# Seven of sixteen chunks of edges: gathered and turned again in layer 1 instead of stored in layer 0

## The diff under test

`KEPT` lists the chunks that are still stored in layer 0 and loaded in layer 1: 0, 1 and every even one. The other seven (3, 5, ... 15) are not stored. In layer 1 GpSimd gathers their 7x32 pieces from `adj` again, ScalarE masks them (now without the count of edges), and VectorE turns them, eight transposes a chunk, during the tiles of the chunk before. The turned blocks go into the same ring of five slots, and the loads skip them. `PASSES` is the order in which chunks are gathered over both layers (16 and then 7).

```diff
--- before.py
+++ after.py
@@ -59,6 +59,8 @@
 SUBS = CT // SBT
 NSUB = T // SBT
 PIECES = HALVES * BK * BK
+KEPT = [0, 1] + list(range(2, NG * COLS, 2))
+PASSES = list(range(NG * COLS)) + [c for c in range(NG * COLS) if c not in KEPT]
 NA = 6
 ER = 5
 RING = 4
@@ -184,8 +186,8 @@
             return [(b, slice(b * BP, (b + 1) * BP)) for b in range(BK)]
 
         def piece(n):
-            g, r = n // (COLS * PIECES), n % (COLS * PIECES)
-            c, r = r // PIECES, r % PIECES
+            g, c = divmod(PASSES[n // PIECES], COLS)
+            r = n % PIECES
             h, k, a = r // (BK * BK), r // BK % BK, r % BK
             return g, c, h, k, a
 
@@ -203,19 +205,23 @@
             act.wait_ge(adj_in_loaded[n % NA], 16 * (n // NA + 1))
             if n >= PIECES and k == 0 and a == 0:
                 act.wait_ge(turned, turn_number(n // PIECES - 1, h, SUBS - 1))
+            counted = cnt[g % 2][:, a, 2 * k + h, c:c + 1] if n < NG * COLS * PIECES else None
             nc.scalar.activation(pack_bytes[h][:, k, a], adj_in[n % NA],
                                  ACT.Sigmoid, bias=half_step[:, 0:1], scale=STEEP,
-                                 accum_out=cnt[g % 2][:, a, 2 * k + h, c:c + 1]).then_inc(masked, 1)
-
-        def turn_number(chunk, h, s):
-            return chunk * HALVES * SUBS + h * SUBS + s + 1
-
-        def turn_edges(dve, chunk, h, s):
-            block = chunk * SUBS + s
+                                 accum_out=counted).then_inc(masked, 1)
+
+        def turn_number(turn, h, s):
+            return turn * HALVES * SUBS + h * SUBS + s + 1
+
+        def stores_into(slot, below):
+            return len([b for b in range(slot, below, ER) if b // SUBS in KEPT])
+
+        def turn_edges(dve, turn, h, s):
+            block = PASSES[turn] * SUBS + s
             if s == 0:
-                dve.wait_ge(masked, chunk * PIECES + (h + 1) * BK * BK)
-            if block >= ER and h == 0:
-                dve.wait_ge(edges_stored[block % ER], 16 * (block // ER))
+                dve.wait_ge(masked, turn * PIECES + (h + 1) * BK * BK)
+            if turn < NG * COLS and h == 0 and stores_into(block % ER, block) > 0:
+                dve.wait_ge(edges_stored[block % ER], 16 * stores_into(block % ER, block))
             nc.vector.transpose(edge_words[:, block % ER, h],
                                 pack_words[h][:, s * SBT:(s + 1) * SBT])\
                 .then_inc(turned, 1)
@@ -963,7 +969,7 @@
                 load_r(sp, r_loaded, 0)
                 for chunk in range(1, NG * COLS + 1):
                     for i in range(PIECES):
-                        if i in (4, 7, 10, 13):
+                        if i in (4, 7, 10, 13) and chunk - 1 in KEPT:
                             store_block((chunk - 1) * SUBS + (i - 4) // 3)
                         if chunk == 1 and i == 14:
                             load_r(sp, r_loaded, 1)
@@ -977,7 +983,7 @@
                 store_out(NG - 1)
                 sp.wait_ge(stored, 16 * NG)
                 for i in range(ER):
-                    sp.wait_ge(edges_stored[i], 16 * len(range(i, NG * NSUB, ER)))
+                    sp.wait_ge(edges_stored[i], 16 * stores_into(i, NG * NSUB))
 
             def scalar_rows(act):
                 def elu(g):
@@ -1143,6 +1149,8 @@
 
             def sync_rows(sp):
                 def load_block(block):
+                    if block // SUBS not in KEPT:
+                        return
                     if block >= ER:
                         sp.wait_ge(formed, (block - ER + 1) * SBT)
                     sp.dma_start(edge_blocks[:, block % ER], edgesT[block]).then_inc(edges_loaded[block % ER], 16)
@@ -1173,7 +1181,8 @@
                 sp.wait_ge(stored, 16 * BK * NG)
 
             def scalar_rows(act):
-                pass
+                for n in range(NG * COLS * PIECES, len(PASSES) * PIECES):
+                    mask_piece(act, n)
 
             def tensor_rows(pe):
                 for g in range(NG):
@@ -1215,6 +1224,9 @@
                                                               xr[:, cols], ALU.mult, ALU.add)
                     last.then_inc(acc_read, 1)
 
+                turn_at = {15: (0, 0), 17: (0, 1), 19: (0, 2), 24: (0, 3), 25: (1, 0), 27: (1, 1), 29: (1, 2), 31: (1, 3)}
+                turn_of = {PASSES[i]: i for i in range(NG * COLS, len(PASSES))}
+
                 fold(h_folded, 0)
                 dve.wait_ge(r_loaded[0], 16)
                 for g in range(NG):
@@ -1225,7 +1237,10 @@
                         m = g * T + j
                         if j % SBT == 0:
                             block = m // SBT
-                            dve.wait_ge(edges_loaded[block % ER], 16 * (block // ER + 1))
+                            if block // SUBS in KEPT:
+                                dve.wait_ge(edges_loaded[block % ER], 16 * stores_into(block % ER, block + 1))
+                            else:
+                                dve.wait_ge(turned, turn_number(turn_of[block // SUBS], HALVES - 1, block % SUBS))
                         if m >= RING:
                             dve.wait_ge(summed, m - RING + 1)
                         form_tile(g, j, wTs[m % RING]).then_inc(formed, 1)
@@ -1233,10 +1248,15 @@
                             fold(h_folded, j // (T // FOLDS) + 1)
                         if j == 3 and g >= 1:
                             finish(g - 1)
+                        if m // CT + 1 in turn_of and j % CT in turn_at:
+                            h, s = turn_at[j % CT]
+                            dve.wait_ge(formed, ((m // CT + 1) * SUBS + s - ER + 1) * SBT)
+                            turn_edges(dve, turn_of[m // CT + 1], h, s)
                 finish(NG - 1)
 
             def pool_rows(pool):
-                pass
+                for n in range(NG * COLS * PIECES, len(PASSES) * PIECES):
+                    load_piece(pool, n)
 
             return sync_rows, scalar_rows, tensor_rows, vector_rows, pool_rows
```

## What the kernel has to compute

```python
h = maximum(layernorm(x), 0)
# layer 0
h = h @ W
e = leaky_relu((h @ a_src)[:, None] + (h @ a_dst)[None, :], 0.2)
att = softmax(where(adj > 0, e, NEG), axis=1)
attention = where(att >= 1e-4, att, 0) * valid.sum(axis=1)[:, None]
x = x + elu(h + attention @ h)
# layer 1: new h = maximum(layernorm(x), 0), its own W and a
x = x + softmax(where(adj > 0, e, NEG), axis=1) @ (h @ W)
```

## Baseline

| | |
|---|---|
| time, median of 3 (lowest to highest) | 2171.67 us (2162.83 to 2172.93) |
| the profiled execution: time, span | 2169.75 us, 2167.9 us |
| busy share: PE, DVE, ACT, POOL | 90%, 75%, 38%, 29% |
| DMA: gathers (software queue), others (hardware queue) | 268.47 MB, 176.44 MB |
| HBM read, written | 365.04 MB, 79.82 MB |
| mean granted TensorE clock | 0.956 of full speed |

### Its profile

The page is one execution under the profiler, slowest core; times in us unless marked ns, Lnnn a source line. Parts: engine busy times, 40 slices in busy tenths (PEclk is TensorE's granted clock), DMA queues, the critical chain, the costliest instruction groups (busy, mean ns, idle before and its releaser), DMA issues. The chain is left out here.

```text
span 2167.9 us, 38155 instructions
## 1 busy us (share of the span) xinstructions
PE 1944.8 (90%) x16852; PEld 1931.1 (89%) x16852; DVE 1622.1 (75%) x1877; ACT 830.0 (38%) x1212; POOL 630.1 (29%) x523
## 2 busy tenths in 40 slices
PE   0569999999898999999892699999999999999997
PEld 0468989999898999999892699999999999999997
DVE  4558877888787788878774677777777777777775
ACT  2957787877778777777601300000000000000000
POOL 3436566666666656665400000000000000000000
PEclk9789999999999999999996799999999999999998
DMA  7889999999999999999713422222232122222210
GB/s 195 272 338 362 357 317 346 344 372 352 338 353 322 340 340 365 342 356 357 271 35 90 159 106 79 98 78 79 78 98 78 65 92 79 98 77 80 79 59 12
DMA packets 156146, 447.47 MB, mean 206 GB/s; under 512 B 13504, under 2 KB 71232, under 8 KB 139328
## 3 DMA queue, kind: packets, MB, share of 16 engines
q0 software_dynamic: 73728, 268.47, 35.5%
q1 hardware_dynamic: 82240, 176.44, 23.0%
HBM read 365.04 MB, written 79.82 MB: 205 GB/s over the span
## 5 line engine op out<-in xcount | busy, mean ns | idle before, releaser
L910 PE MATMUL psum<-h_all,arena 128*128 128x129 f32 x16384 | 1867.9, 278 | 84.2 <-DVE arena L903 84.1
L910 PEld LDWEIGHTS psum<-h_all,arena 128*128 128x128 f32 x16384 | 1861.7, 194 | 89.2 <-DVE arena L903 62.9
L903 DVE SCALAR_TENSOR_TENSOR arena<-arena,rho_col 128x1024 f32<-128x1024 f32 x1024 | 1294.6, 1280 | 323.4 <-PE psum L910 313.1
L206 ACT ACTIVATE arena<-arena,half_step 128x1024 uint8<-128x1024 int32 x512 | 727.0, 1442 | 231.1 <-DMA arena<-in_adj_dram,piece_rows 227.5
L197 POOL DMA_INDIRECT arena<-in_adj_dram,piece_rows x512 | 621.0, 1213 | 430.6 <-ACT arena L206 362.0
L219 DVE STREAM_TRANSPOSE arena<-arena 128x1024 f32<-128x1024 f32 x128 | 157.8, 1236 | 115.8 <-ACT arena L206 115.8
L206 ACT ACTIVATION_READ_ACCUMULATOR arena<-arena,half_step 128x1 f32 x512 | 90.8, 177 | 0.0
L517 PE MATMUL psum<-ident,arena 128*128 128x128 f32 x128 | 27.1, 351 | 54.2 <-DVE arena L399 54.2
L517 PEld LDWEIGHTS psum<-ident,arena 128*128 128x128 f32 x128 | 21.1, 186 | 55.5 <-DVE arena L399 54.8
L525 PE MATMUL psum<-arena 128*128 128x131 f32 x256 | 46.5, 339 | 24.2 <-ACT arena L494 24.2
L525 PEld LDWEIGHTS psum<-arena 128*128 128x128 f32 x256 | 41.2, 242 | 29.4 <-ACT arena L494 29.2
(11 more groups left out here) (99 smaller groups left out, 166.7 us busy)
## 6 DMA issues: line engine op xcount, KB each, us to landing
edgesT<-arena SPq DMA_DIRECT2D x64, 1024.0 KB, 9.8
arena<-edgesT SPq DMA_DIRECT2D x64, 1024.0 KB, 4.8
arena<-in_adj_dram,piece_rows POOLq DMA_INDIRECT x512, 7.8
arena<-r_mid SPq DMA_DIRECT2D x2, 3072.0 KB, 22.5
arena<-in_x_dram SPq DMA_DIRECT2D x16, 256.0 KB, 9.1
h_mid<-h_all SPq DMA_DIRECT2D x16, 256.0 KB, 5.8
arena<-h_mid SPq DMA_DIRECT2D x8, 512.0 KB, 25.2
arena<-in_x_dram SPq DMA_DIRECT2D x32, 128.0 KB, 15.7
```

The source lines that it names most:

```text
L206: nc.scalar.activation(pack_bytes[h][:, k, a], adj_in[n % NA], ACT.Sigmoid, bias=half_step[:, 0:1], scale=STEEP, accum_out=cnt[g % 2][:, a ...
L903: return nc.vector.scalar_tensor_tensor(wT.rearrange("p (k n) -> p k n", k=BK), r_of(g), rho_col[:, j:j + 1], edge_bytes[:, (g * NSUB + j ...
L910: last = nc.tensor.matmul(acc_tile(g, k), wT[:, k * P:(k + 1) * P], h_all[:, j, :], start=(j == 0 and k % 2 == 0), stop=(j == T - 1), skip ...
```

## Timing with the edit

Run time went down by 2.5%.

The changed kernel takes 2114.65 us (median of 4, 2111.18 to 2117.55) against 2168.53 us (median of 4, 2162.83 to 2172.93): ratio 0.9752, 95% interval 0.972 to 0.9785. It is faster by 54 us, where 36 were forecast (2136 us against the 2171.67 us known then), and just outside the range of 2115 to 2160 us. The profiled execution took 2112.39 us, its span is 2110.9 us.

A forecast was written before the change was run, and what follows sets the result against it. The prediction took DMA transfers to bound layer 0: 40 us saved there, less 5 for unevenness, then 5 for layer 1, stated as 35 minus 5, some 30 to 38 us less. It forecast 2136 us, range 2115 to 2160.

The forecast's parts named there:

- The pace of layer 0 before: Layer 0 between 180 and 1034 us: transfers bound it, DMA engines 96 to 98% busy in every group of 122 us.
- The saving of a group: Layer 0 without 28 stores: a group falls from 122 to about 116 us, over 6.6 groups 40 us saved.
- The forecast's price of a store: Layer 0's hardware queue: about 2.7 us of all sixteen DMA engines for a store, 11 us for a chunk.
- 5 for unevenness: Layer 0: 5 us taken off the saving, for uneven odd and even chunks and only six pieces held in advance.
- 5 for layer 1: Layer 1: nearly all regathering work hidden; 2 us lost for TensorE and 3 us at the start.
- TensorE becomes the limit there: Layer 0 after the change: a group needs some 111 us of DMA, less than TensorE's 114.8 us plus about 1 us.
- Layer 1 hides the second gathering: Layer 1: 224 gathers, 224 masks and 56 turns nearly all hidden; 2 us for TensorE, 3 us at the start.
- The strongest way to the other side: Piece-buffer release paces layer 0, so no gain; turns empty layer 1's formed tiles: about 2195 us; slower given 0.05.

## Looking back

### Why the prediction named the right mechanism and too small a gain

**The main cause.** Before the change, the DMA transfers limited layer 0. The 28 stores of 1 MB that the change leaves out took about 2.3 us of all sixteen engines each, and the gathers of the edges used that time instead: 28 x 2.3 = 64 us freed, of which the span got 57 us. A group of layer 0 (1024 target rows against all 64 source tiles, two chunks) fell from 126.6 to 118.4 us. With the stores dropped alone the kernel took 2116.27 us; with the same bytes stored from another tile, so that only the transfers remained and no turn waited for them, 2169.49 us, the time before. This agrees with the Trainium skill, DMA: Bandwidth & Descriptors, "Issuing engines are not separate DMA queues", by which transfers issued by different engines run on the same 16 DMA engines and interleave. Whether the 16 engines themselves or the memory behind them set the price of a store is not separated by any run.

**The pace of layer 0 before (wrong, the step that failed).** The forecast took a group of layer 0 to be 122 us and subtracted from that. 122 us was only the width chosen for the stretches of a table; nothing in the kernel repeats with it. Measured from one group's joined counts (small matmuls that come once in each group) to the next, a group took 126.6 us. The stretches themselves held a hint: from 180 to 1034 us they have 7009 matmul records, 8.2 a microsecond, against 8.9 in layer 1, and 114.85 us x 8.9/8.2 is 125 us.

**The saving of a group (mis-sized).** Forecast: 122 - 116 = 6 us over 6.6 groups, 40 us. Measured: 8.2 us over seven groups, 57.4 us, less 2.4 us lost before the first. The forecast's price of a store was too high as well, 2.7 us instead of 2.3. That price did not enter the sum, since the forecast put the new limit at TensorE's 116 us and not at the 111 us of DMA. Of the two errors the pace alone counts: with 126.6 us in place of 122 the forecast's own sum would have been (126.6 - 116) x 6.6 = 70 us, less the 10 us that it took off (5 for unevenness, 5 for layer 1), 60 us, where 54 us came in the medians and 57 us between the two traces. From the measured pace and price, 126.6 - 4 x 2.3 = 117.4 us is near what came, 118.4 us. The forecast's time also doesn't follow from its own sum: that gave 30 us, and 2136 us is 36 us less than 2171.67 us.

**"TensorE becomes the limit there" (only in part).** The forecast had TensorE as the limit of layer 0 once the stores are gone, at 116 us a group. Of the seven groups after, the first, in which the change only begins to act, took 125.2 us. Four took 115.2 to 116.3 us, about TensorE's own pace with the joined counts, but two took 120.3 and 120.5 us, and the DMA engines were still 96 to 97% busy. TensorE still waits in these three, up to 4.0 us at a time, where VectorE stands before a turn (the transposes of the edges) for its masks. Layer 0 now stands close to both limits.

**What a wait costs TensorE (left out).** The forecast counted the pace of a group alone and did not ask what its extra time over layer 1 consists of. Matmuls of line 910 (916 after) before and after, whole kernel: busy, mean ns | idle before, releaser. Each of the 8192 calls of the two layers leaves two records.

```profile
L910 PE MATMUL psum<-h_all,arena 128*128 128x129 f32 x16384 | 1867.9, 278 | 84.2 <-DVE arena L903 84.1
```

```profile
L916 PE MATMUL psum<-h_all,arena 128*128 128x129 f32 x16384 | 1850.0, 276 | 44.1 <-DVE arena L909 44.1
```

The waits fell by 40.0 us, and the same 16384 records took 17.9 us less: together 57.9 us, where the span fell by 57.0 us. A forecast from waits alone would therefore miss nearly a third. The reason is the clock after a wait. Stretches of the kernel before, right after a wait of 5.98 us that ended at 565.01 us (the first number behind the width is TensorE's busy time, the last three are granted clock, DMA share, GB/s):

```profile
565.00:567.00 2.00, 1.99 (x9) 1.99 (x10) 2.00 (x2) 2.00 (x3) 1.70 (x2) 0.50 0.71 184
567.00:570.00 3.00, 3.00 (x20) 3.00 (x20) 3.00 (x4) 1.75 (x4) 2.39 (x3) 0.66 0.97 389
570.00:575.00 5.00, 5.00 (x48) 5.00 (x47) 5.00 (x5) 1.50 (x2) 3.44 (x3) 1.00 1.02 424
```

TensorE was granted half its clock (the 1.2 GHz level) for the first 2 us, 0.66 on average in the next 3 us, and then the full 2.4 GHz. The 304 records from that wait to the joined counts took 36.15 us; the 304 after the last joined counts, with no wait in front, took 34.19 us. Before, the stretches of 304 and 512 records that follow a wait in the seven groups took 22.1 us more in all than the shortest ones of their length (34.2 and 57.4 us); in the changed kernel it was 5.7 us. The difference, 16.4 us, is most of the 17.9 us. The Trainium skill, TensorE: Matmul & The Clock Gate, "Part 1: The HAM clock gate", has these two levels and the fall to the lower one after idle time; this trace agrees. Not every wait had this effect. Two more of the kernel before (start, us, idle before):

```profile
378.84 60.27 PE L910 MATMUL psum<-h_all,arena 128*128 128x129 f32 x512 [3.16 <-DVE arena L903]
...
628.82 57.44 PE L910 MATMUL psum<-h_all,arena 128*128 128x129 f32 x512 [3.54 <-DVE arena L903]
```

After the wait of 3.16 us the granted clock was 0.66 in the next 3 us, after that of 3.54 us it was 1.00; so the longer of the two lost nothing. A busy DMA alone did not lower the clock: from 1220 to 1260 us of the changed kernel the DMA engines were 99% busy and the granted clock was 1.00.

**Layer 1 hides the second gathering (right, and even better).** Forecast: 5 us lost in layer 1 by gathering, masking and turning seven chunks again. Measured: 0.5 us between the two traces, and with the second gathering alone, all stores kept, 2169.32 us, a ratio of 1.0002 to before (0.9988 to 1.0016). From the wait for the row of r, which layer 1 loads at its start, to the end of the span the three traces with a second gathering have 943.6 to 944.5 us, the two without have 942.8 and 943.4 us. Before the change layer 1 ran at TensorE's pace (busy 199.77 of 200 us, 99.9% where the forecast read 99.8%), and there was room in each resource that the second gathering uses: DMA share 0.25, an idle ScalarE and GpSimd, and on VectorE over 200 us of waiting for TensorE, against 69 us of turns. The wait for the row of r at the layer's start went from 6.58 to 6.73 us, so the first gathers, which start with it at 1167.19 us, cost it 0.15 us at most.

**The strongest way to the other side (did not happen).** It held that the release of the six buffers of gathered pieces, and not bytes, sets layer 0's pace, so that nothing is gained, and that the turns hold up TensorE in layer 1. Leaving out the stores, with six buffers as before, gave 54 us, and putting back their bytes alone, from a tile that no turn waits for, took it away (2169.49 us); so bytes count. In layer 1 TensorE waited as long as before (11.8 us from 1230 to 2090 us with the second gathering alone). The buffers may still have a part: a piece took 8.0 us from issue to landing before and 7.0 us after, in the median, and holds its buffer so long. What more buffers would give was not tried.

### What to carry to other kernels

Where the transfers limit one stage and the next stage has idle engines and idle DMA, a result can be computed again instead of kept: here 28 stores out of the full stage were worth 54 us, and 224 gathers, 224 masks and 56 turns in the other stage cost nothing that shows above an interval of about 3 us. Price a saving from the measured period of the loop, found by an instruction that comes once in each turn of it, and never from the width of a stretch chosen for a table. Where TensorE waits again and again, add to the waits what the matmuls after them lose at the lower clock: here 18 us beside 40 us between the two traces.

### What the runs showed of the hardware that was not expected

A busy share of the DMA engines says little about distance from the limit once the load changes: from 302 to 912 us it was 97% before and 96% after, while a group became 8.2 us shorter. The gathers, 64 pieces a group in both kernels, only followed each other faster: 321 were issued in 630 us before, 348 after. And under this load the stores are cheaper by the byte than the gathers: 2.3 us of all sixteen engines for 1 MB, against about 1.5 us for a gathered piece of 512 KB (82.6% of 630 us for 348 pieces).
